# A graph network block on one core: two tiles of the adjacency chain's rest in the first search, flags asked one by one, the low strip on VectorE

### Which function is being tuned?

```python
def _gat_layer(x, W, adj):                      # third layer, run twice
    proj = x @ W
    Wh, Ws = jnp.split(proj, 2, axis=-1)
    a = jax.nn.softmax(Wh @ Ws.T, axis=-1) * adj
    return jax.nn.leaky_relu(a @ Wh + x, 0.01)

# fourth layer, S = adj + 1 on the diagonal, two steps
Rf = S / jnp.clip(S.sum(axis=1, keepdims=True), 1e-12)
Rb = S / jnp.clip(S.sum(axis=0), 1e-12)[:, None]
for s in range(2):
    A = _adj_from_feats(Xa, W1, W2, W3)         # softmax of the logits, kept to the largest
    Xf, Xb, Xa = Rf @ Xf, Rb @ Xb, A @ Xa       # that hold 0.9 of the mass, and scaled again
    Z = Z + (Xf @ U1[s] + Xb @ U2[s] + Xa @ U3[s])
```

### What was edited?

It has four parts.

- **Two tiles earlier.** With T_FIRST = 2, the rest of the adjacency chain for tiles 0 and 1 is done in the first search: SyncE loads their strips a second time behind the eleven of gather_s, TensorE gathers, turns and projects them behind the scalings and ahead of the first flag, ScalarE does its part (finish_t) behind scale_s. The second search has tiles 2 to 10 left. The projection weights are loaded behind the projections of L2b, and once more where they were loaded before.
- **The first flag amid the chain.** In the second search it stays behind the projection of tile 3, now the second tile of that search. In the first search it stands behind the two tiles.
- **The second flag in the branch.** It has one column (bad) and is raised only if the first flag was. The general search is a branch inside that branch; the small operations for ties stand there without a test of their own. If no row is unsettled, VectorE only marks the two counters and keeps the tiles; that branch now comes first. VectorE waits for the chain's tiles inside the branches. The clearing of tied and bad and a tick are left out, flags is cleared once.
- **The low strip.** VectorE subtracts it, behind the mask and ahead of the read (lo_masked); GpSimd's subtraction is gone.

The diff, cut to its core:

```diff
+T_BANKS = 5
+T_FIRST = 2
...
-            def adj_strips(read):
-                for t in range(NT):
-                    if t >= 2:
-                        sp.wait_ge(read, t - 1)
-                    sp.dma_start(ADJ[:, t % 2, :, :], adjT[:, t * P:(t + 1) * P].rearrange("(j p) i -> p j i", p=P)
-                                 ).then_inc(ld_strip[t % 2], 16)
+            def adj_strips(read, tiles, place):
+                for t in tiles:
+                    for chain, tile in read(t):
+                        sp.wait_ge(chain, tile)
+                    sp.dma_start(ADJ[:, place(t) % 2, :, :],
+                                 adjT[:, t * P:(t + 1) * P].rearrange("(j p) i -> p j i", p=P)
+                                 ).then_inc(ld_strip[place(t) % 2], 16)
+            def u_weights():
+                for c, u in enumerate([u1[0], u2[0], u1[1], u2[1]]):
+                    sp.dma_start(UW[:, :, c * D:(c + 1) * D], w_rows(u)).then_inc(ld_u, 16)
+            sp.wait_ge(projected, PJ["L2b"] + NT)
+            u_weights()
             sp.wait_ge(projected, PJ["L3q"] + NT)
-            adj_strips(s_gathered)
+            adj_strips(lambda t: [(s_gathered, t - 1)] if t >= 2 else [], range(NT), lambda t: t)
+            adj_strips(lambda t: [(s_gathered, NT - 1 + t)], range(T_FIRST), lambda t: NT + t)
             sp.wait_ge(strip_turned, SCO["A0"] + NT)
...
             sp.wait_ge(projected, PJ["L3a"] + NT)
-            for c, u in enumerate([u1[0], u2[0], u1[1], u2[1]]):
-                sp.dma_start(UW[:, :, c * D:(c + 1) * D], w_rows(u)).then_inc(ld_u, 16)
-            adj_strips(t_gathered)
+            u_weights()
+            adj_strips(lambda t: [(t_gathered, t - 1)] if t >= T_FIRST + 2 else [], range(T_FIRST, NT), lambda t: NT + t)
             for k, (t0, t1) in enumerate(PIECES):
...
-            def lo_of_tmp(name, src):
-                def step(t, b):
-                    wait(pool, strip_hi, STR[name] + t + 1)
-                    wait(pool, gathered, GA[name] + t - 1)
-                    pool.tensor_tensor(SL[:, b, :, :], jrows(src[b]), SH[:, b, :, :].bitcast(F32),
-                                       ALU.subtract).then_inc(strip_lo, 1)
-                return step
...
                 pool.wait_ge(proj_hi, PJ[name] + NT)
-                pipeline(pool, (0, q_l2(SCO[name])), (2, lo_of_tmp(name, [TMP, TMP])))
+                pipeline(pool, (0, q_l2(SCO[name])))
...
+            def finish_t(t0, t1):
+                scale_t(t0)
+                for t in range(t0, t1):
+                    if t + 1 < t1:
+                        scale_t(t + 1)
+                    copy_t(t)
+                    out_t(t)
...
                 scale_s(t)
+            finish_t(0, T_FIRST)
             act.wait_ge(projected, PJ["L3q"] + NT)
...
             coarse("A1")
-            scale_t(0)
-            for t in range(NT):
-                if t + 1 < NT:
-                    scale_t(t + 1)
-                copy_t(t)
-                out_t(t)
+            finish_t(T_FIRST, NT)
             act.wait_ge(projected, PJ["L3a"] + NT)
...
             def gather_t(t):
-                pe.wait_ge(ld_strip[t % 2], 16 * ([NT - NT // 2, NT // 2][t % 2] + t // 2 + 1))
+                pe.wait_ge(ld_strip[(NT + t) % 2], 16 * ((NT + t) // 2 + 1))
                 if t >= T_BANKS:
...
                 for j in range(NT):
-                    pe.matmul(t_bank(t), ADJ[:, t % 2, j, :], FG[:, j, :], start=(j == 0), stop=False)
+                    pe.matmul(t_bank(t), ADJ[:, (NT + t) % 2, j, :], FG[:, j, :], start=(j == 0), stop=False)
                 pe.matmul(t_bank(t), ident[:, :], FG[:, t, :], start=False, stop=True).then_inc(t_gathered, 1)
...
             def raised(name, k):
-                c0, c1 = [(0, 1), (1, 3)][k]
                 pe.wait_ge(flag_ready, 2 * (name == "A1") + k + 1)
-                pe.matmul(flag_out[:, c0:c1], onezero[:, 0, 0:1], flags[:, c0:c1], start=True,
+                pe.matmul(flag_out[:, k:k + 1], onezero[:, 0, 0:1], flags[:, k:k + 1], start=True,
                           stop=True).then_inc(flag_sum, 1)
...
                     pe.wait_ge(s_scaled, NT)
+                    for t in range(T_FIRST):
+                        gather_t(t)
+                    pe.wait_ge(ld_u, 16 * 4)
+                    pe.wait_ge(y_from_h, 1)
+                    for t in range(T_FIRST):
+                        turn_t(t)
+                    for t in range(T_FIRST):
+                        project_t(t)
+                    pe.wait_ge(t_done, T_FIRST)
                     raised(name, 0)
...
                 else:
-                    pe.wait_ge(ld_u, 16 * 4)
-                    for t in range(T_BANKS):
+                    pe.wait_ge(ld_u, 16 * 8)
+                    for t in range(T_FIRST, T_FIRST + T_BANKS):
                         gather_t(t)
-                    turn_t(0)
-                    for t in range(NT):
+                    turn_t(T_FIRST)
+                    for t in range(T_FIRST, NT):
                         if t + T_BANKS < NT:
...
                         project_t(t)
-                        if t == 3:
+                        if t == T_FIRST + 1:
                             pe.wait_ge(t_done, t + 1)
...
+                def lo_masked(t, b):
+                    wait(dve, strip_hi, STR[name] + t + 1)
+                    wait(dve, gathered, GA[name] + t - 1)
+                    lo(SL[:, b, :, :], strip, SH[:, b, :, :]).then_inc(strip_lo, 1)
...
-                pipeline(dve, (0, top), (1, mask), (2, read(GA[name], read_l2)))
+                pipeline(dve, (0, top), (1, mask), (1, lo_masked), (2, read(GA[name], read_l2)))
             dve.wait_ge(gather_read, GA["L2b"] + NT)
...
-                def raise_flags(k, *rows):
-                    for c, flag in enumerate(rows, k):
-                        then(dve.tensor_tensor(flag[:, NT - 1:], flag[:, NT - 1:], real[:, :], ALU.mult))
-                        then(dve.tensor_reduce(flags[:, c:c + 1], flag, AX.X, ALU.max))
+                def raised_flag(k, flag, done):
+                    done(dve.tensor_tensor(flag[:, NT - 1:], flag[:, NT - 1:], real[:, :], ALU.mult))
+                    done(dve.tensor_reduce(flags[:, k:k + 1], flag, AX.X, ALU.max))
                     mark(flag_ready)
-                    m = len(rows)
-                    dve.wait_ge(flag_sum, 2 * n + min(k, 1) + 1)
-                    dve.tensor_copy(flag_i[:, k:k + m], flag_out[:, k:k + m]).then_inc(flag_read, 1)
-                    dve.wait_ge(flag_read, 2 * n + min(k, 1) + 1)
-                    return [dve.value_load(flag_i[0:1, c:c + 1], min_val=0, max_val=P) for c in range(k, k + m)]
-                then(dve.memset(tied, 0.0))
-                then(dve.memset(bad, 0.0))
+                    dve.wait_ge(flag_sum, 2 * n + k + 1)
+                    dve.tensor_copy(flag_i[:, k:k + 1], flag_out[:, k:k + 1]).then_inc(flag_read, 1)
+                    dve.wait_ge(flag_read, 2 * n + k + 1)
+                    return dve.value_load(flag_i[0:1, k:k + 1], min_val=0, max_val=P)
+                if n == 0:
+                    then(dve.memset(flags[:, :], 0.0))
                 seq[0] = look_below(dve_seq, seq[0])
                 then(dve.tensor_tensor(open_, short, over, ALU.max))
-                (unsettled,) = raise_flags(0, open_)
-                with dve.If(unsettled >= 1):
+                unsettled = raised_flag(0, open_, then)
+                def settle_ties():
...
                         dve.wait_ge(m, m5 + k)
-                any_bad, any_tied = raise_flags(1, bad, tied)
-                with dve.If(any_bad >= 1):
...
-                with dve.If(any_tied >= 1):
+                    m6 = [m5 + 6]
+                    def step(ins):
+                        m6[0] += 1
+                        ins.then_inc(m, 1)
+                        dve.wait_ge(m, m6[0])
+                    any_bad = raised_flag(1, bad, step)
+                    with dve.If(any_bad >= 1):
...
-                then(tick())
...
-                if name == "A1":
-                    dve.wait_ge(t_done, NT)
                 link_a = chain(dve_tail, 1)
...
-                with dve.If(any_tied >= 1):
+                with dve.If(unsettled < 1):
+                    mark(flag_ready)
+                    mark(flag_read)
+                    dve.wait_ge(t_done, T_FIRST if name == "A0" else NT)
+                    pipeline(dve, (0, keep_e), (2, read(GA[name], read_a)), peel=NT)
+                with dve.If(unsettled >= 1):
+                    settle_ties()
+                    dve.wait_ge(t_done, T_FIRST if name == "A0" else NT)
                     pipeline(dve, (0, keep_untied), (2, read(GA[name], read_a)), peel=NT)
-                with dve.If(any_tied < 1):
-                    pipeline(dve, (0, keep_e), (2, read(GA[name], read_a)), peel=NT)
                 dve.wait_ge(gather_read, GA[name] + NT)
...
```

30 lines of the change are left out of this document (15 added, 15 removed).

### What does the profiler show before the change?

One profiled execution on the slowest core, in us unless ns is written; L12 is line 12 of the kernel. 1 busy time (PEld: TensorE's weight loads), 2 busy tenths in 40 slices (PEclk: granted clock), 3 DMA queues, 4 the chain that ended last, 5 costly groups with the idle time before them and its releaser, 6 DMA issues.

```text
span 1231.1 us, 14056 instructions
## 1 busy us (share of the span) xinstructions
PE 945.5 (77%) x4873; PEld 782.7 (64%) x4873; DVE 782.9 (64%) x1286; ACT 481.9 (39%) x864; POOL 111.4 (9%) x123
## 2 busy tenths in 40 slices
PE   3998899786997979976797049897970599855874
PEld 3788788685997969965586038775430355544763
DVE  4653545542665437874699943235899964959993
ACT  4104655262332422227588112234888411211112
POOL 0000000001453014430400000001000000000000
PEclk9999999987999889998999569999995799997897
DMA  8000000000000000002043000002120010000001
GB/s 330 18 1 4 18 1 1 0 1 1 1 0 18 1 1 1 0 4 54 1 124 87 0 1 1 17 19 63 48 70 0 22 49 24 1 1 1 0 0 46
DMA packets 41808, 31.64 MB, mean 26 GB/s; under 512 B 3154, under 2 KB 39708, under 8 KB 41756
## 3 DMA queue, kind: packets, MB, share of 16 engines
q1 hardware_dynamic: 41756, 30.97, 8.2%
HBM read 29.58 MB, written 1.39 MB: 25 GB/s over the span
## 4 chain that ended last, share of the span: by engine, by line
PE 22%; DVE 13%; issue 13%; ACT 6%; ACTq 0%; DVEq 0%; POOL 0%
PE out L773 5%; ACT u_rows_a L589 3%; PE turned_ps L907 3%; PE scores L889 3%; DVE e_strip L1467 2%; PE scores L804 2%; PE turned_ps L889 2%; DVE small L1252 2%; DVE run L1353 1%; DVE e_strip L1470 1%; DVE e_rows L1473 1%; PE out L898 1%; PE scores L814 1%; DVE tmp L1344 1%; PE scores L683 1%
## 5 line engine op out<-in xcount | busy, mean ns | idle before, releaser
L589 ACT ACTIVATE u_rows_a<-e_rows,small 128x1354 f32<-128x1354 f32 x104 | 146.5, 1411 | 20.0 <-DVE small L1291 20.0
L773 PE MATMUL out<-h_rows,adj_strip 128*128 128x256 f32 x484 | 110.8, 386 | 0.0
L744 PE MATMUL out<-feat,adj_t 128*128 128x256 f32 (+1 forms) x484 | 109.2, 384 | 1.5 <-DVE x_rows L1072 1.5
L744 PEld LDWEIGHTS out<-feat,adj_t 128*128 128x128 f32 x484 | 92.5, 191 | 16.1 <-DVE x_rows L1072 1.9
L773 PEld LDWEIGHTS out<-h_rows,adj_strip 128*128 128x128 f32 x484 | 93.1, 196 | 12.2
L1297 DVE SCALAR_TENSOR_TENSOR tmp<-e_rows,small 128x1354 f32<-128x1354 f32 x52 | 84.5, 1624 | 0.0
L375 POOL TENSOR_TENSOR strip_lo_buf<-tmp,strip_hi_buf 128x1408 fp32r<-128x1408 f32 x22 | 71.5, 3250 | 119.6 <-ACT strip_hi_buf L476 114.4
L483 ACT ACTIVATE y_rows<-scores,small 128x1354 f32<-128x1354 f32 x22 | 30.7, 1394 | 131.5 <-DVE small L1209 131.4
L889 PE MATMUL scores<-feat_fb,adj_strip 128*128 128x512 f32 x154 | 70.7, 617 | 3.5 <-ACT e_rows L575 3.5
L673 PE MATMUL turned_ps<-ident,tmp 128*128 128x128 f32 x132 | 29.3, 318 | 54.8 <-ACT tmp L424 39.8
L1297 DVE SCALAR_TENSOR_TENSOR kept_tile<-e_rows,small 128x1354 f32<-128x1354 f32 x39 | 63.4, 1626 | 0.0
(11 more groups left out here) (326 smaller groups left out, 2270.2 us busy)
## 6 DMA issues: line engine op xcount, KB each, us to landing
adj_strip<-in_adjT SPq DMA_DIRECT2D x22, 704.0 KB, 4.7
adj_t<-in_adjT SPq DMA_DIRECT2D x11, 704.0 KB, 12.6
x_rows<-in_x SPq DMA_DIRECT2D x2, 512.0 KB, 4.2
tmp<-in_L_gnn_W_stack SPq DMA_DIRECT2D x2, 512.0 KB, 4.0
u_weights<-in_L_gnn_U SPq DMA_DIRECT2D x4, 256.0 KB, 3.5
out_rows<-y_rows SPq DMA_DIRECT2D x2, 512.0 KB
tmp<-in_L_gnn_U SPq DMA_DIRECT2D x2, 256.0 KB, 2.9
x_rows<-in_x SPq DMA_DIRECT2D x1, 384.0 KB, 6.7
```

The costliest lines, as they stand in the source:

```text
L589: act.activation(out2[:, (k % 2) * N:(k % 2 + 1) * N], E[:, t, :], [ACT.Relu, ACT.Sign][k % 2], bias=nudged[:, t:t + 1], accum_out=[relu_s ...
L744: ins = pe.matmul(bank[:, 0:n], AT[:, j, cols(t)], features[:, j, 0:n], start=(j == 0), stop=(j == NT - 1))
L773: ins = pe.matmul(OUT[b][:, 0:D], ADJ[:, b, j, :], H[:, j, :], start=(j == 0), stop=(j == NT - 1))
```

### How long did it take before?

| | us |
|---|---|
| median of 3 runs | 1233.69 |
| lowest and highest | 1233.53, 1237.58 |
| the profiled execution | 1233.21 |
| its span, first to last instruction | 1231.1 |
| TensorE busy | 945.5 (77%) |
| VectorE busy | 782.9 (64%) |
| ScalarE busy | 481.9 (39%) |
| GpSimd busy | 111.4 (9%) |

### What did the forecast say?

TensorE was taken to bound the second search, VectorE the first, where TensorE idles. Second search 23.7, first search 0.9 and low strip 4.4 sum to 29.0 us: 1204.2 profiled, 1204.7 median, range 1198 to 1214.

### What happened to the run time?

Change in run time: -2.7%.

| | before | after |
|---|---|---|
| median, us | 1233.66 (4 runs) | 1201.30 (4 runs, 1198.75 to 1202.33) |
| ratio, 95% interval | | 0.9729 [0.9708, 0.9750] |
| the profiled execution | 1233.21 | 1198.75 |
| its span | 1231.1 | 1196.9 |
| VectorE, GpSimd busy | 782.9, 111.4 | 774.0, 37.6 |

The kernel became 32.4 us faster by the medians, where 29.0 were forecast. The 1201.3 lies inside the range, 3.4 us under the forecast. The profiled execution of after is its fastest, 34.5 us under that of before.

The account below looks back on a forecast made before the run.

Parts of the forecast that it names:

- Two steps of TensorE, less a wait and a cold start: Second search: two steps of 15.06 us leave TensorE's chain, 30.1 us, less 5.3 waiting for VectorE and 1.7 restarting.
- cold start: TensorE's first gather after standing still over 5 us runs at the lower clock: 1.7 us, bounds 0 and 1.7.
- The second flag's tail: Behind the second search's second flag: one register read less saves 0.57 us; the 2.75 us at the branch stays.
- The first search: Stage receiving two tiles: flag some 4 us later, first kept tile 3.3 earlier, 2.4 paid after; 0.9 us gained.
- the exit: Behind the first search's eleven tiles: VectorE branches over unused code before marking the next weights ready; 2.4 us, between 0.11 and 2.75.
- The low strip: End of the two masked-attention layers: VectorE's shorter subtraction cuts TensorE's last waits, 2.2 us a layer, 4.4 for two.
- (a): First search pays more: TensorE at the lower clock throughout, branch at its dearest; gain 20 us, 1213.5; chance 0.15.
- (b): Masked layers: VectorE becomes the bound, 10.3 us a tile against TensorE's 8.9; 28 us lost, 1237; chance 0.03.
- (c): First search takes the slow path at its first flag, second look and dropping: 128 us, 1333; chance 0.02.
- (d): Second search: VectorE's second look becomes its end, needing 7 us more than reckoned; about 1206; chance 0.72 jointly with forecast.
- (e): Cheaper than reckoned: no restart at low clock, cheap branch after the first search, 3 us a masked layer; 1198; chance 0.08.

### Why was the prediction right, point by point?

- **Two steps of TensorE, less a wait and a cold start: right.** Forecast 30.1 - 5.3 - 1.7 = 23.1 up to the second flag. Measured 26.9 and 23.7 in two profiles of after and 23.5 with the tiles alone. The wait was 5.59, the gather behind it 11.17. TensorE stayed the bound, by 6.3 us (the tick at 1064.04, the flag at 1070.30), where over 6 was forecast; the run with the flag amid the gather shows the cost of the wait. What exceeds 23.1 in the first profile goes with a granted clock of 0.98.
- **The second flag's tail: mis-sized.** One register read less was put at 0.6, and the branch's 2.75 was to stay. It fell to 0.50, and 5.77 became 2.37: 3.4 instead of 0.6. The chain of waits of after, start, us, what:

```profile
1071.34 0.06 DVEq L1457
1071.40 0.50 issue
1071.90 0.23 DVE small L1474
```

  I had applied the rule of the Trainium skill's page "Runtime: NRT & Kernel Launch" (section "Instruction fetch mechanics") to the jump as if its price went with what is jumped over. The rule speaks of whether the target lies in the two pages held. The two runs that changed only code that is never executed (1.23 to 3.58, 4.20 to 1.59) agree with it, and so does the 4.11 that became 2.05 by a shift; where the pages lie, no run here shows.
- **The first search: right in both terms, in part by luck.** Forecast 3.3 gained and 2.4 paid at the exit; measured 3.1 and 2.4, in the second profile 3.2 and 2.6. The 3.3 had a term too small and one too large. The cold start was put at 1.7; the first early gather took 12.65 where the next took 9.60, so 3.1:

```profile
679.67 12.65 PE L893 MATMUL scores<-feat_fb,adj_strip 128*128 128x512 f32 x22 [13.26 <-ACT feat_fb L603]
```

  From the end of these gathers to the flag's matmul 14.2 us were forecast, and it took 13.3. The same line shows that the gather waits for ScalarE's rows and not for its strip, as forecast. The run with the last reads behind the branches shows that the gap belongs to the exit of the branch: where VectorE waits anyway, it is hidden. That 2.4 was so near is luck: the row it was taken from fell to 0.33 when the search ahead of it was cut short.
- **The low strip: right at the ends, with a term left out.** Forecast 4.4, measured 5.7 and 4.9 in the two profiles of after, 5.2 alone. Cut at VectorE's mark for the second layer's weights, 398.83 us in both, L2a gained 2.3 (149.56 to 147.22) and L2b 3.3 (156.52 to 153.20), where 2.2 each were forecast. From the turn of the last strip it is 12.7 instead of 15.0 us to that mark in L2a, and 19.0 instead of 21.1 to the norm in L2b: 2.3 and 2.1, as forecast. What the prediction had put at nothing is the steady state: TensorE was busy all the time, but in L2b its eight steps took 1.1 us longer with the subtraction on GpSimd, where VectorE's maximum came late. A busy share of 1 did not mean that it lost nothing. The subtraction at 1.63 and the adds at 0.43 came as estimated, and VectorE did not become the bound: busy 46.66 of 62.52.
- **The rivals.** (a), (b) and (c) did not occur. (d), VectorE as the end of the second search, needed 6.3 us more; VectorE comes level with TensorE as soon as TensorE's wait is taken away, and it is the end with a third tile, where TensorE waits 6.84 us for its mark. (e) came nearest in time. Of its terms the 3 a layer nearly came, the cold start and the exit did not become cheaper; the cheap jump was the one behind the second flag, where it had named the exit.

In sum 23.7 + 0.9 + 4.4 became, in the profiled execution, (26.9 + 3.8) + 0.7 + 5.7, less 2.8 in stretches that the change does not touch: 34.2 of span. By the medians it is 32.4.

### What carries over to other kernels?

Move work from the stage where an engine is the bound to one where it is idle, and stop where the stage that receives it begins to wait: here the best count was the one at which both sides wait a little, and the place of one flag was worth another 8.4 us. Place a flag's matmul amid other work of the asking engine and the jump over unused code in front of a wait, not behind the last result (the trace shows that gain, the time alone did not). A busy share of 1 is no proof that an engine loses nothing: compare its steps from tile to tile. When stages are compared between two profiles, take them from a common event inside the kernel and not from the start of the span, and take a second profile: here stages that nothing had touched differed by 2 us and more.

### What did the runs show of the hardware?

Code that is never executed has a price on VectorE. With the fall-back search cut out of the kernel before, nothing else being changed, three gaps in which VectorE waits for nothing that the profile shows went from 4.11, 2.32 and 4.20 us to 2.08, 0.33 and 1.59, and the time fell by 0.6%. An edit in another layer, the low strip, changed one of them from 4.11 to 2.05. So a part of what an edit appears to bring can be the place of the code behind it; of the 7.3 us of the low strip alone about 2 stood in that gap.

VectorE's adds of 256 columns are slow beside GpSimd's subtraction: 2.03 us in the mean before, 0.43 in the run of the low strip alone.
